# A perceiver block on one core: the last ctx tile stored contiguously, the LoRA loads placed earlier, and Wo's row sums divided anew

## What was changed

The host stores the last k tile of ctx as three blocks, each with both batches' columns side by side, so a piece is one run per partition in memory and in `raw`. lora_A and lora_B are loaded behind Wq's first piece; lora_B is stored eight times over and comes in one load. Of Wo's row sums ScalarE takes tiles 0, 2, 3, 4, 5 and VectorE tiles 1, 6, 7, each at another place in its program.

```diff
+        def ctx_words(b, k, cols):
+            width = cols.stop - cols.start
+            at0 = unit(b, k) * E + cols.start if k < KT - 1 else unit(0, k) * E + B * cols.start + b * width
+            return raw[:, at0:at0 + width]
...
             for j, cols in enumerate(LAST_PIECES):
-                sp.dma_start(raw_v[:, KT - 1, :, cols], ctx_in[KT - 1][:, :, cols]).then_inc(s_ctx[KT - 1 + j], 16)
+                c0, c1 = B * cols.start, B * cols.stop
+                sp.dma_start(last_words[:, c0:c1], ctx_last[:, c0:c1]).then_inc(s_ctx[KT - 1 + j], 16)
...
                 sp.dma_start(wq[:, h, ks, :], wq_in[c]).then_inc(s_wq[c], 16)
+                if c == 0:
+                    sp.dma_start(aTs[:, :, :], aT.rearrange("p (k n) -> p k n", k=KT)).then_inc(s_aT, 16)
+                    sp.dma_start(bTs[:, :], bT).then_inc(s_bT, 16)
                 if c == 1:
                     sp.dma_start(wv[:, :, :], wv_in).then_inc(s_wv, 16)
...
                 sp.dma_start(wo[:, 2 * c:2 * c + 2, :], wo_in[c]).then_inc(s_wo[c], 16)
-                if c == 1:
-                    sp.dma_start(aTs[:, :, :], aT.rearrange("p (k n) -> p k n", k=KT)).then_inc(s_aT, 16)
-                    for j in range(P // LORA_R):
-                        sp.dma_start(bTs[j * LORA_R:(j + 1) * LORA_R, :], bT).then_inc(s_bT, 16)
...
-            sum_wo(2)
+            sum_wo(0)
             exponent(0, 0)
             exponent(0, 1)
             take_pT(0, 0)
             take_pT(0, 1)
             take_inverse(0)
-            for k in (3, 4, 5):
+            for k in (2, 3, 4):
                 sum_wo(k)
             take_queries(1)
-            for k in (6, 7):
-                sum_wo(k)
+            sum_wo(5)
             exponent(1, 0)
...
-            dve.wait_ge(s_wo[0], 16)
-            for k in range(2):
+            def row_sum(k):
+                dve.wait_ge(s_wo[k // 2], 16)
                 nc.vector.tensor_reduce(wo_sum[:, k:k + 1], wo[:, k, :], AX.X, ALU.add).then_inc(s_wsv, 1)
...
             inverse_sums(0)
+            row_sum(1)
             normalise(0)
             dve.wait_ge(s_q, 2)
             rotate(2, QP[:, :], qr[:, HALF:E], rot[:, HALF:E], 16)
+            row_sum(6)
+            row_sum(7)
             shift(1, 0)
...
                 if j == 0:
-                    pe.wait_ge(s_wsv, 2)
-                    pe.wait_ge(s_ws, 4 * a + 2)
+                    pe.wait_ge(s_wsv, 1 + 2 * a)
+                    pe.wait_ge(s_ws, 3 + 2 * a)
```

More of the change, by code:

```diff
@@ L65, with build @@
 S1, S2, Z1, Z2 = range(4)
-def build(nc, x, ctx_in, params, consts, wk_in, wv_in, wq_in, wo_in, qwT, aT, bT, bias, scales, out):
+def build(nc, x, ctx_in, ctx_last, params, consts, wk_in, wv_in, wq_in, wo_in, qwT, aT, bT, bias, scales, out):
     with ExitStack() as es:
@@ L285, in _ @@
             raw_v = raw[:, :].rearrange("p (k b n) -> p k b n", k=KT, b=B)
+            last_words = raw[:, B * (KT - 1) * E:]
             for k in range(KT - 1):
@@ L354, in quantise_second @@
                 u = unit(1, k)
-                nc.scalar.activation(ctx_bytes[:, u * E:(u + 1) * E, 0][:, cols], raw[:, u * E:(u + 1) * E][:, cols],
+                nc.scalar.activation(ctx_bytes[:, u * E:(u + 1) * E, 0][:, cols], ctx_words(1, k, cols),
                                      ACT.Identity, scale=sc[:, 1:2], bias=par[:, Z2:Z2 + 1]).then_inc(s_u8a, 1)
@@ L394, in sum_wo @@
                 act.wait_ge(s_wo[k // 2], 16)
-                if k >= 4:
-                    act.wait_ge(s_ws, k - 3)
+                if k >= 3:
+                    act.wait_ge(s_ws, k - 2)
                 nc.scalar.activation(unused[k % 2], wo[:, k, :], ACT.Copy,
@@ L447, in _ @@
             nc.gpsimd.tensor_scalar(x0r[:, :], xs[:, :], rowsum[:, 1:2], 0.0, ALU.add, ALU.add).then_inc(s_x0r, 1)
-            pool.wait_ge(s_bT, 16 * (P // LORA_R))
+            pool.wait_ge(s_bT, 16)
             nc.gpsimd.tensor_copy(bF[:, :], bTs[:, :]).then_inc(s_bh, 1)
@@ L549, in _, with quantise @@
             nc.vector.tensor_copy(identb[:, :], ident).then_inc(s_cb, 1)
-            def quantise(u, cols):
-                src = raw[:, u * E:(u + 1) * E]
+            def quantise(b, k, cols):
+                u = unit(b, k)
                 to = ctx_bytes[:, u * E:(u + 1) * E, 0]
-                nc.vector.tensor_scalar(to[:, cols], src[:, cols], sc[:, 1:2], par[:, Z2:Z2 + 1],
+                nc.vector.tensor_scalar(to[:, cols], ctx_words(b, k, cols), sc[:, 1:2], par[:, Z2:Z2 + 1],
                                         ALU.mult, ALU.add).then_inc(s_u8, 1)
@@ L572, in _ @@
                 for b in range(B if k < KT - 2 else 1):
-                    quantise(unit(b, k), slice(0, E))
+                    quantise(b, k, slice(0, E))
             for j, cols in enumerate(LAST_PIECES):
                 dve.wait_ge(s_ctx[KT - 1 + j], 16)
-                quantise(unit(0, KT - 1), cols)
+                quantise(0, KT - 1, cols)
             dve.wait_ge(s_x0r, 1)
@@ L1025, in by_tile @@
         return w.reshape(KT, P, -1).transpose(1, 0, 2)
+    by_k = rows("ctx_4096").reshape(B, KT, P, E).transpose(1, 2, 0, 3)
     arrays = {
         "x": rows("x").reshape(P, E),
-        "ctx": rows("ctx_4096").reshape(B, KT, P, E).transpose(1, 2, 0, 3),
+        "ctx": by_k[0:KT - 1],
+        "ctx_last": _np.concatenate([by_k[KT - 1][:, :, cols].reshape(P, -1) for cols in LAST_PIECES], 1),
         "params": params,
@@ L1038 @@
         "aT": rows("L0_ffn_lora_A").T.reshape(KT, P, LORA_R).transpose(1, 0, 2).reshape(P, KT * LORA_R),
-        "bT": rows("L0_ffn_lora_B").T,
+        "bT": _np.tile(rows("L0_ffn_lora_B").T, (P // LORA_R, 1)),
         "bias": rows("L0_ffn_bias").reshape(E),
```

## The computation

```python
x = x + matmul(fake_quant(layernorm(x)), fake_quant(ctx_4096))       # x: (2, 64, 1024), ctx: (2, 1024, 1024)
x = x + attention(layernorm(x), Wq, Wk, Wv, Wo)                      # 32 heads of 32, 8 kv heads, causal, rotary
n = layernorm(x)
x = x + (n @ (qweight * scales[:, None]).T + bias) + 2 * ((n @ lora_A.T) @ lora_B.T)   # rank 16
```

## Baseline

| | before |
|---|---|
| time, median of 3 runs | 90.39 us (90.36 to 92.22) |
| the profiled execution's own time | 90.75 us, span 89.0 us |
| busy: TensorE, VectorE, ScalarE, GpSimd | 72.7, 53.4, 33.2, 23.4 us |
| granted TensorE clock | full in all 40 slices |
| loads, slices 7 to 13 of 40 (2.225 us each, from 13.35 us) | 416, 427, 427, 389, 321, 429, 427 GB/s |
| loads, slices 20 to 23 (from 42.28 us) | 413, 255, 182, 313 GB/s |
| chain that ended last | DMA 47%, TensorE 35% |

### Profiler output for the unedited kernel

How to read it: one execution, slowest core, us unless ns; L and a number is a source line. 1 busy time by engine, 2 the same in 40 slices (tenths; PEclk the granted TensorE clock), 3 DMA queues, 4 the chain that set the end, 5 groups by cost and what they waited for, 6 DMA issues and landing times.

```text
span 89.0 us, 1471 instructions
## 1 busy us (share of the span) xinstructions
PE 72.7 (82%) x583; PEld 46.2 (52%) x583; DVE 53.4 (60%) x116; ACT 33.2 (37%) x59; POOL 23.4 (26%) x17
## 2 busy tenths in 40 slices
PE   0039279696579999999999499999989999999950
PEld 0013047463246785446865065457557747786850
DVE  4398999966359555006398381552983146758670
ACT  2400540000392980001073756929477901470000
POOL 7990069600000000000000079939940000000000
PEclk9999999999999999999999999999999999999999
DMA  2899999999999999999999999970000000000113
GB/s 24 331 392 432 427 438 416 427 427 389 321 429 427 438 409 416 416 403 414 413 255 182 313 407 364 377 297 33 0 0 7 0 0 0 0 0 0 51 71 113
DMA packets 6519, 22.83 MB, mean 257 GB/s; under 512 B 753, under 2 KB 2929, under 8 KB 4849
## 3 DMA queue, kind: packets, MB, share of 16 engines
q1 hardware_dynamic: 6224, 22.68, 67.6%
q10 hardware_dynamic: 288, 0.07, 0.4%
HBM read 22.22 MB, written 0.52 MB: 256 GB/s over the span
## 4 chain that ended last, share of the span: by engine, by line
DMA 47%; PE 35%; SPq 6%; DVE 4%; ACT 3%; issue 1%
DMA raw<-wo_dram 25%; DMA raw<-ctx_dram 23%; PE bank L863 13%; PE bank L957 9%; PE bank L789 4%; SPq L287 4%; PE bank L827 2%; DVE ctxq L629 2%; DVE rmax L627 1%; SPq L289 1%; PE bank L840 1%; ACT ctxq L382 1%; ACT q L397 1%; PE bank L848 1%; PE bank L816 1%
## 5 line engine op out<-in xcount | busy, mean ns | idle before, releaser
L863 PE MATMUL bank<-raw,turned 128*128 128x512 f32 (+2 forms) x48 | 15.3, 455 | 0.0
L555 DVE TENSOR_SCALAR ctxq<-raw,sc,par 128x1024 uint8<-128x1024 f32 (+2 forms) x16 | 12.6, 831 | 4.0 <-DMA raw<-ctx_dram 4.0
L789 PE MATMUL bank<-wq,nT 128*128 128x512 f32 x32 | 14.9, 599 | 0.0
L755 PE MATMUL bank<-ctxq,shift_parts 128*64 128x256 f16 (+1 forms) x96 | 10.5, 311 | 3.6 <-ACT ctxq L355 1.7
L863 PEld LDWEIGHTS bank<-raw,turned 128*128 128x128 f32 x48 | 8.6, 190 | 4.6 <-issue 4.0
L730 PE MATMUL bank<-warmb 128*128 128x512 bf16 x18 | 6.0, 476 | 5.9 <-DVE stats L521 5.9
L449 POOL CAST bF<-bTs 128x1024 fp32r<-128x1024 f32 x1 | 1.0, 1037 | 34.7 <-DMA bTs<-bT_dram 34.7
L755 PEld LDWEIGHTS bank<-ctxq,shift_parts 128*64 128x64 f16 x96 | 5.0, 109 | 7.2 <-DVE ctxq L555 4.7
L789 PEld LDWEIGHTS bank<-wq,nT 128*128 128x128 f32 x32 | 5.7, 190 | 5.1 <-issue 5.0
L755 PE MATMUL bank<-ctxq,q1T 128*64 128x256 f16 (+1 forms) x48 | 7.6, 308 | 0.0
L355 ACT ACTIVATE ctxq<-raw,par,sc 128x256 uint8<-128x256 f32 (+2 forms) x4 | 3.1, 816 | 11.1 <-DMA raw<-ctx_dram 11.1
(11 more groups left out here) (117 smaller groups left out, 114.3 us busy)
## 6 DMA issues: line engine op xcount, KB each, us to landing
raw<-ctx_dram SPq DMA_DIRECT2D x7, 1024.0 KB, 12.2
wq<-wq_dram SPq DMA_DIRECT2D x4, 1024.0 KB, 16.9
raw<-wo_dram SPq DMA_DIRECT2D x4, 1024.0 KB, 18.8
wk<-wk_dram SPq DMA_DIRECT2D x1, 1024.0 KB, 14.4
wv<-wv_dram SPq DMA_DIRECT2D x1, 1024.0 KB, 16.4
raw<-qwT_dram SPq DMA_DIRECT2D x1, 1024.0 KB, 19.7
xs<-x_dram SPq DMA_DIRECT2D x1, 512.0 KB, 3.7
raw<-ctx_dram SPq DMA_DIRECT2D x1, 512.0 KB, 20.2
```

The lines of the kernel that those rows point to most:

```text
L555: nc.vector.tensor_scalar(to[:, cols], src[:, cols], sc[:, 1:2], par[:, Z2:Z2 + 1], ALU.mult, ALU.add).then_inc(s_u8, 1)
L755: last = nc.tensor.matmul(XP[j][toks, 0:c1 - c0], lhsT(toks), ctxq[:, at0 + c0:at0 + c1], start=(k == 0 and n == 0), stop=(k == KT - 1 and ...
L789: last = nc.tensor.matmul(dst, nT[:, k, :], weight(k), start=(k == 0), stop=(k == KT - 1))
L863: last = nc.tensor.matmul(WOP[j][:, 0:n], cT[:, k, :], wo_row[:, k, row0:row0 + n], start=(k == 0), stop=(k == KT - 1))
```

## Timing with the edit

The kernel now needs 1.3% less time.

| | before | after |
|---|---|---|
| time, median | 90.38 us | 89.23 us |
| ratio, 95% interval | | 0.9873 [0.9847, 0.9900] |
| TensorE busy in 45 to 50 and 50 to 55 us | 4.83 and 3.73 us | 5.00 and 5.00 us |
| GB/s in 45 to 50 us | 220 | 415 |
| loads, slice 11 of 40 (from 22.25 us) | 321 GB/s | 399 GB/s |

The kernel is 1.15 us faster, 1.3%. Some executions take 1.4 to 3.6 us longer than the fastest of the same kernel, and the ratios leave them out: one of four of the kernel after (the profiled one, 90.81 us), seven of 42 of the kernel before, and five of ten with the contiguous ctx tile alone, where the reason stays open.

What follows compares the result with a forecast made beforehand. The prediction took the kernel, where the change acts, to be set by loads and then by TensorE. Its sum was 90.39 - 1.44 (TensorE's wait) - 0.45 (contiguous last ctx tile) = 88.5 us, range 87.6 to 89.3.

Steps and rivals of the forecast that it cites:

- the wait that goes: Before the transposes of the first exponentials: TensorE's whole 1.44 us idle time before 51.27 goes, with ScalarE summing Wo's first quarter.
- The term of the ctx tile: At the loads of ctx: the contiguous last tile closes part of the dip to 321 GB/s; 0.45 us taken as gain.
- room to later quarters of Wo: In the 220 GB/s stretch: lora_B's eight narrow loads leave it, so later quarters of Wo come earlier; no separate gain.
- The row sums on VectorE: Before the second scores' maximum: two row sums, 2 x 1.2 us, just fit where VectorE stood 2.61 us.
- The feared late landing of Wo's last quarter: Strongest way to a slower kernel: landing at 59.5 or after, VectorE's sums delay the second group's maximum; about 90.9 us.

## Looking back

### Why the prediction was right, and its gain too large

The forecast was 88.5 us, in a range of 87.6 to 89.3, and the measured time 89.23. The direction and the main mechanism were right, and two terms of the sum were too large: the wait that goes (taken at 1.44 us) and the contiguous ctx tile (taken at 0.45). That the time still lies in the range, 0.07 us from its end, is in part luck: about 0.5 us of the gain needed the early load of lora_B, by a way that the forecast did not have. The outcome given the highest chance, faster by over 2% (0.55), did not come.

- **The main cause, as forecast.** In the kernel before, ScalarE stood idle until Wo's second quarter landed (2.09 us in the profiled execution, to 49.54), summed a row tile of it and only then took the first exponentials; TensorE ran dry for 1.44 us. With the change ScalarE first sums a row tile of the first quarter, which has landed by then, and TensorE is busy for 5.00 of 5.00 us from 45 to 50 and again from 50 to 55, where it had 4.83 and 3.73. The new order of sums alone, with all loads as before, took 89.76 us against 90.52, and its transposes start without a wait. With everything but the ctx part changed and only that first sum put back on the second quarter, the kernel took 89.78 us against 89.25.
- **The size of that term was read from one execution.** The wait follows the landing of the quarter, and that is not the same in every execution. The profiled one took 90.75 us, 0.37 over the median of 90.38; an execution of the kernel with only the ctx tile changed, which has the same wait, had the landing at 49.12, a wait of 0.95 and took 90.37. If all of the 0.37 us lies in that wait, it is worth about 1.44 - 0.37 = 1.07 us at the median (an estimate), and the whole change gave 1.15. So the forecast took the wait of a long execution off the time of a median one.
- **The term of the ctx tile, 0.45 us, was wrong.** The contiguous tile alone gave a ratio of 0.9994 [0.9953, 1.0034], and the changed kernel without it 89.25 us, with it 89.23. The dip in the loads did close (321 to 399 GB/s), but the tile before the last one landed no sooner (23.89 and 23.74 with the contiguous tile, 23.66 and 23.76 without). From there ScalarE rounds for 3.0 us in a row, TensorE starts behind the first of these roundings, and its first projection starts no earlier (30.38 with the tile alone, 30.31 before). The forecast had seen that ScalarE waits only 0.17 us for the last piece, and added 0.28 us for an earlier landing of the tile before, for which no row spoke.
- **The loads do more than the forecast said, and by another way.** It had them give room to later quarters of Wo, with no term of their own. That happened: the stretch from 45 to 50 us moves 415 GB/s instead of 220. But once ScalarE's first sum is on the first quarter and VectorE's sums come later, no engine waits for any quarter of Wo in the traces, whether the loads are moved or not. What counts is when lora_B comes. Loaded late, with the sums spread anew, it starts GpSimd's work on it at 51.41, beside VectorE's copy of the reciprocals, which then takes 1.06 us instead of 0.43 (in the kernel before the copy came at 52.84, when the cast was just over). TensorE stands 0.23 us and comes to the next transposes 0.34 us later (52.78 against 52.44), the kernel with the new sums alone is 0.5 us slower (89.76 against 89.25). With GpSimd's work held back until that copy was done, the copy took 0.43 us again, but the work met the second rotation's last addition (1.77 us instead of 0.69) and cost more: 90.34 us.
- **Either part alone was not enough.** The new sums alone took 89.76 us, with the new wait just told. The moved loads alone took 90.12 against 90.52: the second quarter then landed at 48.43, still after ScalarE was free, and the first quarter came 1.3 us later, so that VectorE's two row sums, first in its line, held back the first scores' maximum. The change moves those sums too, worth 0.2 to 0.3 us once the loads are moved (90.12 against 89.78, in both of which ScalarE first sums a tile of the second quarter).
- **The row sums on VectorE fit, as forecast**: 2.34 us in a gap of 2.61, with 0.35 us left. The feared late landing of Wo's last quarter, which would have held these sums up, did not come: they start without a wait.

### What to carry to other kernels

When a filler on a helper engine stands ahead of work on the critical chain, let it use data that is surely there; which buffer it reads first was worth 0.5 us here, the faster loading of the last ctx tile nothing that could be measured. When a load is moved, ask which engine's work starts when it lands: here that was worth as much. Before a gap of one trace goes into a sum, compare that execution's own time with the median: the same wait for a landing was 1.44 us in one execution and 0.95 in another, where the whole gain was 1.15. Here GpSimd's work cost nothing where VectorE's operations read PSUM or were off the chain, and a wait that merely moved it moved the loss to a worse place.

### What the runs showed of the hardware that was not expected

VectorE and GpSimd held each other up, and only in some operations. The timeline of the changed kernel:

```profile
34.20 4.75 POOL L459 TENSOR_TENSOR bF<-bTs,bF 32x1024 fp32r<-32x1024 f32 x2
34.35 2.21 DVE L488 TENSOR_TENSOR rs<-rs 128x1 f32<-128x1 f32 x1
...
36.59 2.42 DVE L600 TENSOR_SCALAR rot_tab<-cst,rs 128x64 f32<-128x64 f32 x1
```

A product of two columns took 2.21 us and the scaling of a small table 2.42, each until one of GpSimd's two subtractions (2.34 us each) was over; in the kernel before they took 0.16 and 0.25. Both read and write SBUF. It went the other way in the kernel before: the first subtraction started at 52.84 together with VectorE's copy of the reciprocals; the copy took its 0.43 us, the subtraction 2.65. The addition that ends the key's rotation took 1.79 us in the changed kernel without the ctx part, 0.42 in the kernel before. Operations with an input in PSUM were not touched (the rotation's products, 0.41 us beside GpSimd's subtraction as without it), nor was a row sum from SBUF (1.21 us beside it and without it). In the changed kernel all this is hidden, since the next user on TensorE comes later.

The Trainium skill, "SBUF — State Buffer", section "Who interferes with whom", says that VectorE and GpSimd share a pair of ports held for a whole instruction, that a VectorE instruction with two SBUF inputs contends with a GpSimd instruction that reads SBUF, that copies and tensor_scalar can take the pair too, and that a tensor_reduce on trn2 never does. The traces agree in each of these: the product of two columns went from 0.16 to 2.21 us, the copy of the reciprocals beside GpSimd's cast from 0.43 to 1.06, the scaling from 0.25 to 2.42, and the row sum stayed at 1.21.

From 45 to 50 us, while the eight loads of lora_B to 16 partitions each were under way, the kernel before kept the 16 DMA engines busy at a share of 1.06 and moved 220 GB/s. With lora_B loaded earlier, as one load to all 128 partitions, that stretch shows 1.02 and 415 GB/s, and no slice from 26.7 to 35.6 us, up to and past the landing of that load, less than 407. A load issued before the narrow ones landed later with them: Wo's second quarter landed at 49.54 and 49.12 in two executions with the narrow loads issued behind it, and at 48.43 and 48.55 in two without them, though these had 576 KB more ahead of it. That the narrow loads hold it up is what these four landings suggest; no run changed them alone.
